# Feed-forward rows of the first pairs prepared one attention step sooner in a fused decoder layer

## The chip, the cores and the metric

The kernel runs on one core of one Trainium2 chip. The metric is device microseconds of the whole program, the median of several runs. A profile is one execution of the same program, recorded by the hardware profiler.

## The reference

One decoder layer over x of shape (16, 128, 256), in float32, with three residual blocks: a mixture of experts, an attention against a context, and a feed-forward block.

```python
x = x + _L0_attn_ref(_layernorm(x, axis=-1), ...)            # mixture of 8 experts, two per token, and a shared one
x = x + _L0_xattn_ref(_layernorm(x, axis=-1), ctx_2048, ...) # softmax(theta(ctx) . phi(x)) . g(x), normalised, relu, out_w
x = x + _L0_ffn_ref(_layernorm(x, axis=-1), L0_ffn_w1, L0_ffn_w2, L0_ffn_w3)
```

The last block is the one whose preparation is moved:

```python
def bitlinear(x, w):
    xn = rmsnorm(x)
    xq = xn + jax.lax.stop_gradient(activation_quant(xn) - xn)   # 127 levels by the row's absolute maximum
    wq = w + jax.lax.stop_gradient(weight_quant(w) - w)          # clip(round(w / mean|w|), -1, 1)
    return jnp.einsum('bsi,oi->bso', xq, wq)
h = jax.nn.silu(bitlinear(x, w1)) * bitlinear(x, w2)             # 256 -> 1024
return bitlinear(h, w3)                                          # 1024 -> 256
```

## The kernel before

The 16 batches of 128 rows are 16 tiles, worked on in 8 pairs (NP = 8). Five engine programs are written out by hand, each a list of instructions in a fixed order; the engines meet only at semaphores. No planner reorders anything, so the order on an engine is the order of the code.

After the experts come ten attention steps, p from -1 to 9 (`for p in range(-1, NP + 2)`, one such loop for each engine). In a step, four pairs are in flight: `ahead` = p + 1 (expert rows added, statistics, the rows normalised), `here` = p (theta, phi and g products, scores, maximum and exponentials), `back` = p - 1 (probabilities scaled, transposed, the product with g, statistics over the pair) and `last` = p - 2 (normalisation, relu, the product with out_w, the residual). What a step does on VectorE (DVE), in this order: L1026 reciprocals of the sums of `back`; L1036 to L1040 statistics of `last`; L960 expert rows of `ahead`; L1056 the second half of the normalisation of `last`, which waits for GpSimd's L591; L1067 g of `here`; L1076 to L1082 statistics of the rows of `ahead`; L1089 maxima of the scores of `here`; L1095 to L1102 statistics of the product of `back`; L1113 the offset of the rows of `ahead`, which ScalarE's L1355 needs; L1124 the residual of `last`.

GpSimd (POOL) has in a step L591 (a power for `last`), L601 (the context added to x for `here`), L605 (a power for `ahead`) and, in the earlier steps, four gathers of expert rows (L516). ScalarE (ACT) has L1310 (scaling the probabilities), L1318 and L1320, L1326, L1331 (relu), L1347 (exponentials), L1355. TensorE (PE) has the products L1560 to L1632 of the four pairs; L1589 are the transposes of the probabilities, L1602 the scores, L1612 the product with g, L1620 that with out_w, L1632 a small one for the statistics.

The feed-forward block is prepared inside these steps. Its three weight matrices are jobs 7, 8 and 9: `round_weights` (DVE L748, 128x2048 float32), then `less_magic` (ACT L1186), then in the next step `clip_weights` (DVE L754). The table `FFN_JOB_AT` names the step of each. The rows of a pair go through `row_stats` (DVE L967, L970), `centre_rows` (POOL L537 to L541), `row_absmax` (DVE L974), `row_scales` (POOL L547 to L558), `transpose_rows_of` (PE L1520) and `rows_back` (ACT L1281). Then comes `up(j)` for tile j (PE L1494: two halves, each two products of 512 columns over two slices of the features), `gate(j)` (ACT L1258), `hidden(j)` (DVE L981), `hidden_absmax(j)` (DVE L986), `squares(j)` (ACT L1269), `hidden_scales` (POOL L564 to L575), `whole_hidden` (ACT L1264), `transpose_hidden` (PE L1506), `hidden_back` (DVE L992 or ACT L1275), `down` (PE L1528), `finish` (DVE L999). After step 9 a loop `ffn_step(n)`, n from 1 to 9, runs this for the remaining pairs, each engine with its own order.

In the kernel before, the rows of pairs 0 and 1 are prepared in steps 7 and 8, those of pair 2 in step 9, and tiles 0 and 1 have their up products in step 8.

## Time and profile before

| What | Value |
|---|---|
| Median of three runs | 313.85 us (312.84 to 316.43) |
| The profiled execution's own time | 313.4 us |
| Its span, from the first to the last instruction | 311.5 us |
| Mean granted TensorE clock | 0.752 |
| Busy: TensorE, VectorE, ScalarE, GpSimd | 193.8, 225.4, 224.5, 145.3 us |

VectorE and ScalarE are the busiest, with 72% of the span each. The attention steps that the change touches lie between 154 and 230 us from the span's start, the feed-forward loop between 230 and 311. All times below are counted from the span's start. In a timeline row stand start, duration, engine, line, operation, operands and count; a number in square brackets is the idle time of the engine before it, with what ended it. TensorE's clock stands as a share of 2.4 GHz: 1.00 or 0.50, and between them where a stretch saw both.

### The profile page before, as it was taken

Reading aid. Unit: us, or ns where it says so; the run is one execution under the profiler, and the core shown is the slowest. Engines: PE = TensorE matmul, PEld = TensorE weight load, DVE = VectorE, ACT = ScalarE, POOL = GpSimd, SP = SyncE. Lnnn points to the kernel's source line nnn. Section 1 sums busy time; section 2 is a strip of 40 time slices with the busy share of each in tenths; the row PEclk is TensorE's granted clock in tenths of the full one; section 3 lists DMA queues with packets and bytes.
Section 4 is the critical chain, followed back from the end, with each engine's and each line's share of the span. In section 5 each row is a group of like instructions: output and inputs, shape, how many; then the busy total and the mean of one; then the engine's idle time right before and its main releaser. Section 6 shows DMA issues by size and latency. Waiting matters only on the chain.

```text
span 311.5 us, 4220 instructions
## 1 busy us (share of the span) xinstructions
PE 193.8 (62%) x1106; PEld 114.5 (37%) x1106; DVE 225.4 (72%) x635; ACT 224.5 (72%) x492; POOL 145.3 (47%) x263
## 2 busy tenths in 40 slices
PE   0861450553457642768978849848567768877853
PEld 0210440342335410454646426533224444434442
DVE  4668679938988786745797889972886896877622
ACT  1577976598887963478767967972557997989772
POOL 6550078110111157777546632483068678675330
PEclk9995565566776775557695885985987998979879
DMA  6999977660043123235456340000000000110011
GB/s 181 341 348 346 179 194 198 212 225 0 0 130 123 36 66 103 68 96 87 83 76 67 71 66 0 1 1 0 2 0 17 22 32 17 35 37 17 17 36 50
DMA packets 24775, 27.87 MB, mean 89 GB/s; under 512 B 3888, under 2 KB 21808, under 8 KB 24752
## 3 DMA queue, kind: packets, MB, share of 16 engines
q1 hardware_dynamic: 22640, 21.81, 23.4%
q0 software_dynamic: 2112, 5.79, 10.3%
q8 instruction: 9, 0.15, 0.2%
q14 instruction: 14, 0.11, 0.1%
HBM read 21.79 MB, written 5.80 MB: 89 GB/s over the span
## 4 chain that ended last, share of the span: by engine, by line
POOL 19%; DVE 18%; PE 18%; issue 15%; ACT 12%; SPq 10%; DMA 6%; POOLq 0%; DVEq 0%; ACTq 0%
POOL raw_region L516 5%; SPq L416 5%; PE bank L1494 4%; DMA x_sb<-in_x_dram 3%; SPq L417 3%; ACT work_region L1149 2%; PE bank L1528 2%; PE bank L1402 2%; DVE work_region L981 2%; ACT work_region L1219 2%; PE bank L1575 2%; ACT work_region L1258 2%; POOL work_region L552 2%; ACT work_region L1227 2%; DVE m L719 1%
## 5 line engine op out<-in xcount | busy, mean ns | idle before, releaser
L1494 PE MATMUL bank<-row_region,work_region 128*128 128x512 bf16 x128 | 37.7, 445 | 3.2 <-DVE work_region L981 3.1
L1402 PE MATMUL bank<-ident,work_region 128*128 128x128 f32 x56 | 15.2, 448 | 35.7 <-ACT work_region L1149 35.7
L516 POOL DMA_INDIRECT raw_region<-expert_rows,tok_slot x32 | 31.4, 980 | 11.8 <-issue 8.9
L1258 ACT ACTIVATE work_region<-bank,work_region 128x512 f32<-128x512 f32 x32 | 22.0, 687 | 18.1 <-PE bank L1494 9.7
L510 POOL TENSOR_TENSOR m<-m,minus_half 128x4 f32<-128x4 f32 x7 | 7.1, 1013 | 50.8 <-DVE m L919 50.8
L981 DVE TENSOR_TENSOR work_region<-bank,work_region 128x512 f32<-128x512 f32 x32 | 21.9, 689 | 10.3 <-ACT work_region L1258 9.6
L1528 PE MATMUL bank<-row_region,work_region 128*128 128x256 bf16 x128 | 20.0, 309 | 6.9 <-DVE work_region L992 4.5
L1402 PEld LDWEIGHTS bank<-ident,work_region 128*128 128x128 f32 x56 | 8.1, 203 | 41.4 <-ACT work_region L1149 41.4
L504 POOL DMA_INDIRECT work_region<-centred_rows,slot_tok x12 | 13.0, 1086 | 21.1 <-DVE slot_tok L835 17.8
L1494 PEld LDWEIGHTS bank<-row_region,work_region 128*128 128x128 bf16 x128 | 13.2, 112 | 23.8 <-issue 14.1
L1264 ACT ACTIVATE work_region<-work_region,magic 128x1024 f32<-128x1024 f32 x16 | 19.6, 1231 | 1.1 <-POOL work_region L573 1.1
L1347 ACT ACTIVATE work_region<-bank,work_region 128x256 f32<-128x256 f32 x32 | 14.7, 472 | 7.5 <-DVE work_region L1089 7.5
L986 DVE TENSOR_REDUCE work_region<-work_region 128x1 f32<-128x1024 f32 x16 | 19.4, 1215 | 0.3
L1528 PEld LDWEIGHTS bank<-row_region,work_region 128*128 128x128 bf16 x128 | 13.1, 108 | 11.8 <-DVE work_region L992 5.3
L999 DVE SCALAR_TENSOR_TENSOR work_region<-bank,work_region,x_sb 128x256 f32<-128x256 f32 x16 | 7.7, 481 | 13.1 <-PE bank L1528 13.1
L1149 ACT ACTIVATE work_region<-work_region,magic,m 128x256 f32<-128x256 f32 x28 | 14.6, 594 | 3.4 <-DVE m L723 3.4
L960 DVE SCALAR_TENSOR_TENSOR x_sb<-raw_region,tok_w,x_sb 128x256 f32<-128x256 f32 x32 | 16.4, 559 | 0.6 <-POOLq L608 0.6
L1269 ACT ACTIVATE work_region<-work_region 128x1024 bf16<-128x1024 f32 x16 | 16.7, 1043 | 0.0
L1506 PE MATMUL bank<-ident_half,work_region 128*128 128x128 f16 x128 | 10.3, 226 | 9.8 <-ACT work_region L1264 9.8
L1310 ACT ACTIVATE work_region<-work_region 128x256 f32<-128x256 f32 x32 | 13.6, 497 | 1.6 <-DVE work_region L1026 1.6
L1219 ACT ACTIVATE work_region<-work_region,magic,m 128x128 f32<-128x128 f32 x28 | 11.5, 489 | 4.0 <-DVE m L887 4.0
L1326 ACT ACTIVATE work_region<-bank 128x512 f32<-128x512 f32 x16 | 9.2, 595 | 7.2 <-PE bank L1589 7.2
(255 smaller groups left out, 605.7 us busy)
## 6 DMA issues: line engine op xcount, KB each, us to landing
digit_region<-in_L_ffn_w_dram SPq DMA_DIRECT2D x3, 1024.0 KB, 8.6
centred_rows<-row_region SPq DMA_DIRECT2D x1, 2080.0 KB, 15.8
x_sb<-in_x_dram SPq DMA_DIRECT2D x4, 512.0 KB, 8.0
digit_region<-in_x_by_feature_dram SPq DMA_DIRECT2D x4, 512.0 KB, 8.7
raw_region<-in_L_attn_Wg_dram SPq DMA_DIRECT2D x1, 2048.0 KB, 13.7
work_region<-in_ctx_dram SPq DMA_DIRECT2D x8, 256.0 KB, 2.8
out_dram<-work_region SPq DMA_DIRECT2D x16, 128.0 KB, 1.7
expert_rows<-raw_region SPq DMA_DIRECT2D x3, 512.0 KB, 3.1
```

What stands on the lines that cost most here:

```text
L516: nc.gpsimd.indirect_dma_start(yg[:, k, j, :], None, y_dram, bass.IndirectOffsetOnAxis(ap=tok_slot[:, k, j:j + 1], axis=0)).then_inc(yg_in ...
L960: nc.vector.scalar_tensor_tensor(out=x_sb[:, j, :], in0=yg[:, k, j, :], scalar=tok_w[:, k, j:j + 1], in1=x_sb[:, j, :], op0=ALU.mult, op1= ...
L981: nc.vector.tensor_tensor(fh[:, j % 4, i * HALF:(i + 1) * HALF], bank[2 * i + 1][:, :], fsg[:, i, :], ALU.mult).then_inc(f_h, 1)
L986: nc.vector.tensor_reduce(fu[:, j // 2 % 2, 1, j % 2:j % 2 + 1], fh[:, j % 4, :], AX.X, ALU.max, apply_absolute_value=True).then_inc(f_ama ...
L1149: nc.scalar.activation(qm[:, n % 2, t, :], xn[:, n % 2, t, :], ACT.Identity, bias=magic[:, 0:1], scale=m1[:, n % 2, 4, t:t + 1]).then_inc( ...
L1219: nc.scalar.activation(hm[:, b, t, :], hn[:, b, t, :], ACT.Identity, bias=magic[:, 0:1], scale=m2[:, b, 10, t:t + 1]).then_inc(e_hm, 1)
L1258: nc.scalar.activation(fsg[:, i, :], bank[2 * i][:, :], ACT.Silu, scale=fx[:, n % 2, 7, q:q + 1]).then_inc(f_sg, 1)
L1264: nc.scalar.activation(fh[:, j % 4, :], fh[:, j % 4, :], ACT.Identity, bias=magic[:, 2:3], scale=fu[:, j // 2 % 2, 8, j % 2:j % 2 + 1]).th ...
L1269: nc.scalar.activation(fsq[:, j % 2, :], fh[:, j % 4, :], ACT.Square, accum_out=fu[:, j // 2 % 2, 0, j % 2:j % 2 + 1]).then_inc(f_sq, 1)
L1402: ins = nc.tensor.transpose(bank[4 + t // 2][:, c:c + P], qm[:, n % 2, t, k * P:(k + 1) * P], ident[:, :])
L1494: ins = nc.tensor.matmul(bank[2 * i + u][:, :], fqT[:, n % 2, q, k, :], up_q[u][:, k, i * HALF:(i + 1) * HALF], start=(k == 0), stop=(k == ...
L1528: ins = nc.tensor.matmul(bank[7][:, j % 2 * H:(j % 2 + 1) * H], fhT[:, j % 2, k * P:(k + 1) * P], down_q[:, k, :], start=(k == 0), stop=(k ...
```

## The change

It moves work by one step, and changes no instruction. The three rounding jobs go from steps 4, 5 and 6 to 3, 4 and 5, and with them ScalarE's part and the clips. The statistics, centring, maxima and scaling of pairs 0 and 1 go from step 7 to step 6 (the scaling of pair 1 from 8 to 7), those of pair 2 from 9 to 8. ScalarE takes both transposed pairs directly after scaling the probabilities. On TensorE the transposes of pair 1 stand beside those of pair 0, and `up(0)`, which stood after L1620, stands ahead of L1612.

```diff
-        FFN_JOB_AT = {4: MOE_JOBS, 5: MOE_JOBS + 1, 6: MOE_JOBS + 2}
+        FFN_JOB_AT = {3: MOE_JOBS, 4: MOE_JOBS + 1, 5: MOE_JOBS + 2}
...
# GpSimd, in a step
+                if p == NP - 1:
+                    row_scales(1)
                 if p == NP:
-                    row_scales(1)
-                if p == NP + 1:
                     centre_rows(2)
...
-                if p == NP - 1:
+                if p == NP - 2:
                     centre_rows(0)
                     centre_rows(1)
                     row_scales(0)
...
# VectorE, ahead of L1056
-                if p == NP - 1:
+                if p == NP - 2:
                     row_stats(0)
                     row_stats(1)
+                if p == NP:
+                    row_stats(2)
...
# VectorE, ahead of L1113
-                if p == NP - 1:
+                if p == NP - 2:
                     row_absmax(0)
                     row_absmax(1)
...
# VectorE, at the end of a step
-                if p == NP + 1:
-                    row_stats(2)
...
# ScalarE
                 if p == NP:
                     rows_back(0)
+                    rows_back(1)
...
                 if p == NP:
-                    rows_back(1)
                     gate(0)
                     gate(1)
...
# TensorE
                 if p == NP:
                     transpose_rows_of(0)
+                    transpose_rows_of(1)
...
                 if p == NP:
-                    transpose_rows_of(1)
+                    pe.wait_ge(a_tvar, NP - 1)
+                    up(0)
...
-                if p == NP:
-                    pe.wait_ge(a_tvar, NP - 1)
-                    up(0)
```

How the instructions stand now is shown at two places. The first is VectorE in step 6, from the maxima of the scores to the residual. L1095 to L1102 are the statistics of the product with g, L1113 is the offset that ScalarE waits for, L754 the clip of a weight matrix. Before:

```order
L1089 TENSOR_REDUCE work_region<-bank 128x2 [waits a_exp,a_s] x2
L1095 BN_STATS work_region<-bank 128x6 [waits a_tx]
L1097 BN_AGGR work_region<-work_region 128x2 [waits a_stps,dve_chain]
L1101 COPY work_region<-work_region 128x1 [waits a_row]
L1102 SCALAR_TENSOR_TENSOR work_region<-work_region 128x1
L1113 SCALAR_TENSOR_TENSOR work_region<-work_region 128x2 [waits dve_chain,a_rstd]
L754 TENSOR_SCALAR row_region<-row_region 128x2048 [waits wi_done]
L1124 SCALAR_TENSOR_TENSOR x_sb<-bank,abias,x_sb 128x256 [waits a_res,a_wo]
```

And in the changed kernel, where the same lines are two numbers further on from L1056 to L1124:

```order
L1091 TENSOR_REDUCE work_region<-bank 128x2 [waits a_exp,a_s] x2
L1097 BN_STATS work_region<-bank 128x6 [waits a_tx]
L1099 BN_AGGR work_region<-work_region 128x2 [waits a_stps,dve_chain]
L1103 COPY work_region<-work_region 128x1 [waits a_row]
L1104 SCALAR_TENSOR_TENSOR work_region<-work_region 128x1
L974 TENSOR_REDUCE work_region<-work_region 128x2 [waits dve_chain,f_c]
L974 TENSOR_REDUCE work_region<-work_region 128x2 [waits f_c]
L1115 SCALAR_TENSOR_TENSOR work_region<-work_region 128x2 [waits a_rstd]
L754 TENSOR_SCALAR row_region<-row_region 128x2048 [waits wi_done]
L1126 SCALAR_TENSOR_TENSOR x_sb<-bank,abias,x_sb 128x256 [waits a_res,a_wo]
```

The two maxima of the feed-forward rows (L974), which wait for GpSimd's centring (semaphore f_c), now stand ahead of the offset of the last pair, one step before they did.

The second place is TensorE in step 8, from the last L1632 of step 7 to the one of step 8. Before:

```order
L1520 MATMUL bank<-ident_half,work_region 128x128 [waits a_exp,f_qm]
L1520 MATMUL bank<-ident_half,work_region 128x128 x3
L1589 MATMUL bank<-ident,work_region 128x128 [waits a_pTsb,a_pn]
L1589 MATMUL bank<-ident,work_region 128x128 x3
L1589 MATMUL bank<-ident,work_region 128x128 [waits a_xout,a_pTsb,a_pn]
L1589 MATMUL bank<-ident,work_region 128x128 x3
L1520 MATMUL bank<-ident_half,work_region 128x128 [waits a_exp,f_qm]
L1520 MATMUL bank<-ident_half,work_region 128x128 x3
L1612 MATMUL bank<-work_region 64x256 [waits a_h2,a_pTsb,a_gsb]
L1612 MATMUL bank<-work_region 64x256 x3
L1620 MATMUL bank<-work_region,out_w 128x256 [waits a_xout,a_relu]
L1620 MATMUL bank<-work_region,out_w 128x256
```

In the kernel before, the eight products of up(0) (L1494) and L1632 follow these. In the changed kernel, from the last L1589 on, it reads:

```order
L1590 MATMUL bank<-ident,work_region 128x128 [waits a_xout,a_pTsb,a_pn]
L1590 MATMUL bank<-ident,work_region 128x128 x3
L1494 MATMUL bank<-row_region,work_region 128x512 [waits f_qT,a_tvar]
L1494 MATMUL bank<-row_region,work_region 128x512 x3
L1494 MATMUL bank<-row_region,work_region 128x512 [waits f_qT]
L1494 MATMUL bank<-row_region,work_region 128x512 x3
L1614 MATMUL bank<-work_region 64x256 [waits a_h2,a_pTsb,a_gsb]
L1614 MATMUL bank<-work_region 64x256 x3
L1622 MATMUL bank<-work_region,out_w 128x256 [waits a_xout,a_relu]
L1622 MATMUL bank<-work_region,out_w 128x256
L1631 MATMUL bank<-work_region 128x2 [waits a_xout,a_st]
```

up(0) has passed the product with g (L1612, now L1614) and that with out_w (L1620, now L1622), and the second pair's transposes stand ahead of L1590.

## Rows read from the trace of the kernel before

**Rows 1.** The page: its first line.

```profile
span 311.5 us, 4220 instructions
```

**Rows 2.** Busy time by stretch: us, TensorE, weight loads, VectorE, ScalarE, GpSimd, clock, DMA.

```profile
198.50:207.30 8.80, 5.67 (x42) 3.68 (x42) 8.13 (x28) 7.11 (x19) 7.27 (x11) 1.00 0.01 2
...
240.30:249.60 9.30, 6.99 (x56) 4.10 (x54) 8.18 (x14) 8.66 (x12) 5.96 (x18) 1.00 0.09 31
249.60:260.40 10.80, 8.44 (x55) 4.70 (x53) 8.10 (x15) 8.78 (x12) 8.63 (x25) 0.84 0.07 24
```

**Rows 3.** Single lines on VectorE: durations min/median/max in ns, first and last start.

```profile
L748 DVE TENSOR_SCALAR digit_region<-digit_region,winv x3: 1272/1891/1896, 169.1 to 191.2; 128x2048 f32<-128x2048 f32 x3
...
L754 DVE TENSOR_SCALAR row_region<-row_region x3: 683/686/687, 186.7 to 205.9; 128x2048 bf16<-128x2048 bf16 x3
...
L974 DVE TENSOR_REDUCE work_region<-work_region x8: 675/685/686, 204.7 to 278.1; 128x2 f32<-128x512 f32 x8
...
L1124 DVE SCALAR_TENSOR_TENSOR x_sb<-bank,abias,x_sb x16: 472/476/484, 155.4 to 226.1; 128x256 f32<-128x256 f32 x16
...
L981 DVE TENSOR_TENSOR work_region<-bank,work_region x32: 678/691/692, 218.8 to 294.5; 128x512 f32<-128x512 f32 x32
```

**Rows 4.** Timeline of VectorE, steps 4 and 6 to the first feed-forward step.

```profile
168.65 0.48 DVE L1056 SCALAR_TENSOR_TENSOR work_region<-bank,work_region 128x256 f32<-128x256 f32 x1 [1.47 <-POOL work_region L591]
...
194.71 1.29 DVE L1089 TENSOR_REDUCE work_region<-bank 128x2 f32<-128x512 f32 x2
...
197.02 0.16 DVE L1113 SCALAR_TENSOR_TENSOR work_region<-work_region 128x2 f32<-128x2 f32 x1 [0.15 <-DVE work_region L1102]
...
199.40 0.74 DVE L967 BATCH_NORM_STATS2 work_region<-x_sb 128x6 f32<-128x256 f32 x2
...
201.26 0.45 DVE L1056 SCALAR_TENSOR_TENSOR work_region<-bank,work_region 128x256 f32<-128x256 f32 x1
...
202.35 1.29 DVE L1089 TENSOR_REDUCE work_region<-bank 128x2 f32<-128x512 f32 x2 [0.31 <-PE bank L1602]
...
215.10 0.43 DVE L1095 BATCH_NORM_STATS2 work_region<-bank 128x6 f32<-128x256 f32 x1 [4.68 <-PE bank L1612]
...
220.76 1.22 DVE L986 TENSOR_REDUCE work_region<-work_region 128x1 f32<-128x1024 f32 x1
...
234.91 0.69 DVE L992 TENSOR_SCALAR work_region<-bank 128x1024 bf16<-128x1024 f16 x1 [0.25 <-PE bank L1506]
```

**Rows 5.** Timeline of GpSimd, steps 6 and 7.

```profile
194.77 0.71 POOL L605 TENSOR_TENSOR work_region<-work_region,minus_half 128x2 f32<-128x2 f32 x1 [4.22 <-DVE work_region L1082]
...
200.93 1.04 POOL L537 TENSOR_TENSOR work_region<-x_sb,work_region 128x512 f32<-128x512 f32 x1
...
203.12 1.04 POOL L537 TENSOR_TENSOR work_region<-x_sb,work_region 128x512 f32<-128x512 f32 x1
```

**Rows 6.** Timeline of TensorE, step 6 to the first feed-forward step.

```profile
187.95 1.11 PE L1566 MATMUL bank<-work_region,phi_w 128*64 128x256 f32 x4
...
198.39 0.65 PE L1566 MATMUL bank<-work_region,phi_w 128*64 128x256 f32 x4 [0.44 <-ACT work_region L1355]
...
202.28 1.09 PE L1612 MATMUL bank<-work_region 128*64 128x256 f32 x8
...
208.75 0.61 PE L1520 MATMUL bank<-ident_half,work_region 128*128 128x128 f16 x4 [3.74 <-POOL work_region L552]
...
213.07 1.98 PE L1612 MATMUL bank<-work_region 128*64 128x256 f32 x8
...
216.14 3.14 PE L1494 MATMUL bank<-row_region,work_region 128*128 128x512 bf16 x8
...
230.07 1.89 PE L1494 MATMUL bank<-row_region,work_region 128*128 128x512 bf16 x8 [0.97 <-DVE work_region L981]
...
236.04 1.91 PE L1528 MATMUL bank<-row_region,work_region 128*128 128x256 bf16 x8
```

**Rows 7.** Timeline of ScalarE, start of step 8.

```profile
207.45 1.70 ACT L1310 ACTIVATE work_region<-work_region 128x256 f32<-128x256 f32 x4 [0.93 <-DVE work_region L1026]
```

## The prediction

> **What bounds the kernel now.** I read the page first: the profiled execution has a span of 311.5 us [rows 1] in a run of 313.4 us, 0.45 below the median of 313.85. Only the stretch from 156 us on can change, so the views that matter are the timelines of the engines there. Steps are named by the program's p; step 6 on DVE starts at 188.04, step 7 at 198.5, step 8 at 207.3, and the feed-forward loop follows.
>
> In steps 3 to 7 DVE has hardly a pause: in step 7 it is busy 8.13 of 8.80 us [rows 2]. In steps 4 and 5 it does pause, 1.47 us before L1056, for POOL, which issues four gathers first [rows 4]. In step 8 the bound moves: ScalarE's L1310 starts at 207.45 [rows 7], TensorE works at the low clock, DVE stands still for 4.68 us until L1612 is done, and and the absolute maximum of the first hidden tile (L986) ends at 220.76 + 1.22 = 221.98 [rows 4, 6]. From there up and down products, gate and product hand over to each other every 9.3 or 10.8 us [rows 2].
>
> **The change part by part.**
>
> *Weights rounded a step sooner.* Three L748, three L1186 and three L754 move from steps 4 to 7 into 3 to 6. In step 3 DVE gets an L748 that has no pause to fall into. Its rows are 1.27, 1.89 and 1.90 [rows 3]; the two long ones run beside POOL's residual addition L601, the short one has POOL idle beside it. In step 3 the L601 is over when L1056 ends, so I take +1.27; 1.89 is the other end. L1186 follows on ScalarE, which waits for DVE there anyway: nothing. The Trainium skill, "SBUF — State Buffer", section "Who interferes with whom", has VectorE's two-port modes and GpSimd exclude each other for a whole instruction; by it the new L748 is short when POOL has finished and long when not, which the three rows bear out. The clip of step 4 (0.69) [rows 3] goes into the pause of 1.47 of step 5: nothing. Step 5 has a round and a clip before and after.
>
> *Row work in step 6.* The round leaves (−1.27), two row_stats come in: in step 7 they take 201.26 − 199.40 = 1.86 [rows 4]. So everything behind them in step 6 is late by 1.27 − 1.27 + 1.86 = 1.86. POOL's L605, at 194.77, then starts at 196.63, and the first centring L537 at 197.4. The two L537 of before start 2.19 apart and last 1.04 [rows 5], so the second ends at 197.4 + 2.19 + 1.04 = 200.6. On DVE both row_absmax (L974, 0.69 each [rows 3]) now stand ahead of L1113, which the ScalarE rows of the next pair (L1355) wait for. L1113 stood at 197.02; with 1.86 it is 198.9, the first L974 ends at 199.6, the second waits for POOL until 200.7 and ends at 201.4. **L1113 is late by 4.4 us**, of which 1.1 is a new wait. Queued behind it: the clip, the residual additions, and L1026, with which step 7 starts.
>
> *Step 7.* DVE gets rid of 1.86 + 1.37 + 0.69 = 3.9 us here, but that is no longer its bound: L1355 ends at about 202.7 and TensorE needs its phi, g, transposes and scores before DVE's L1089. That chain, from L1566 to L1089, took 202.35 − 198.39 = 3.96 us at the high clock and 194.71 − 187.95 = 6.76 at the low one [rows 4, 6]. TensorE has about 2.9 us of nothing before it. In the trace the clock was high to the end of step 7 and low after the pause of 3.74 us before 208.75 [rows 6]; in step 6 it was low too after a pause. So I take the low level: L1089 at 202.75 + 6.76 = 209.5. From L1089 at 202.35 over the exponentials and the table load to L1310 at 207.45 it took 5.1, of which ScalarE stood idle 0.93 for DVE [rows 7]; that leaves 4.17, and L1310 starts at 213.7 instead of 207.45, **6.2 late**. POOL's queue is passed too: L591 of step 7 now stands behind row_scales(0), until about 205.5, and that of step 8 behind row_scales(1) and the residual addition, until about 211. Both end before the chain through TensorE does, so they are hidden; with a fast step 7 they would be what DVE's L1056 waits for next. The Trainium skill, "TensorE: Matmul & The Clock Gate", section "HAM oscillation — how this bites in real kernels", says that idle gaps put the array back to half rate and the next block starts cold; the rows of steps 6 and 8 agree.
>
> *Step 8.* Now the preparations pay: both row transposes are in place, POOL's row_scales(1) no longer ends the wait, and the product up(0) follows the attention transposes. L1310 takes 1.70, the first rows_back 0.6, so up(0) starts at 216.0. TensorE has by then been busy without a long pause since 202.75, and in step 6 the clock came back after a stretch like that, so the high level holds: 1.89 for eight L1494 against 3.14 low [rows 6]. That is 217.9. The last attention product L1612 now stands behind it: 1.09 high (1.98 low), 219.0. On DVE the four statistics (0.96) and two L1124 (0.88 together) stand ahead of the first hidden product, so up(0)'s early end buys nothing by itself: 220.85. Two L981 (1.28 to 1.38) [rows 3] and L986 (1.22) end at 223.35, against 221.98: **+1.4**. Step 8 gives back 4.8 of the 6.2.
>
> *Step 9 and the first feed-forward step.* The same instructions follow 1.4 later. Row_stats(2) (0.99) and the wait for centre_rows(2) are gone from DVE and 2.2 us from POOL, but DVE and POOL wait there for L1258 and for squares, late themselves. What is gained is the wait of down(0), which stood behind POOL's rows: L992 at 234.91 becomes about 236.0, and L1528, at 236.04, about 236.7. **The loop starts 0.65 us late.** Its order is unchanged, so I carry that to the end.
>
> Sum: 1.27 + 0.59 + 2.5 (L974 twice, and the wait) + 1.8 (clock of step 7 and lost pauses) − 4.8 − 0.7 = +0.65. 313.4 + 0.65 = 314.05 in the profiled execution's terms, **314.5 us** by the median. What the unknown ends add: 0.6 if L748 takes 1.89.
>
> **The rivals.** (1) *The clock stays high in step 7.* The pause before it, 2.9 us, is shorter than the 3.74 after which the clock was seen low. L1310 then starts 2.8 sooner, step 8 is no slower, and the loop begins 1.45 + 0.7 = about 2.1 sooner than before, up to 3.4 if up(2), the first product of the loop, runs at the high clock too (1.89 in place of 3.14): 310.5 to 311.7 by the median. POOL's L591 in steps 7 and 8 speaks against the whole of it. 20%.
> (2) *Slower: the clock does not come back in step 8.* The place is up(0) and the L1612 behind it, with DVE queued behind both. Price: 3.14 − 1.89 = 1.25 and 1.98 − 1.09 = 0.9, with 0.62 for the longer L748: 0.65 + 2.8 = 3.4 later, 317.3. It decides if TensorE is at the low level when up(0) starts, as it was at 216.14 [rows 6]. In step 6 it was low from 187.95 to the scores at 194.7 and high at 198.39; step 7 has about ten such microseconds before up(0), with pauses among them, so it is near. 17%.
> (3) *The loop changes its beat.* Its steps alternate between 9.30 us at clock 1.00 and 10.80 at 0.84 [rows 2]. A loop that starts at another moment may have one or two slow steps less or more, 1.5 each: 311.5 to 317.5. 18%, both ways alike.
> (4) *The change is hidden altogether*, since DVE's work in sum is the same: within 0.3 us. The wait for POOL in step 6 speaks against it. It falls into my range.
>
> **How the numbers follow.** My case, with (4), has 45% and its own range is 313 to 316. Eight in ten need the near ends of (1) and (3) and (2) nearly whole: 310.9 to 317.4. A measurement of this kernel can tell about 1%, 3.1 us, from no change. Faster by more needs under 310.7: the far part of (1) and some of (3), 17%. Slower by more needs over 317.0: half of (2), some of (3), and what my sum may have missed on the path of step 6, 18%. Within 1%: 65%.
>
> **What the profile would show.** L748 once before 162 us, 1.27 long. In step 6 a wait of L974 for POOL of about 1.1 us and L1115 (the former L1113) near 201.4. Then a clock of 0.5 in 203 to 211 and 1.00 at up(0), near 216; L1310 near 213.7; L986 ending near 223.4; the first up product of the loop near 238.5. If L1310 starts before 211.5, step 7 ran at the high clock and rival 1 holds. If up(0) takes 3 us, it is rival 2. If the loop starts where I say and the end differs by more than 1 us, it is rival 3. I am wrong in the mechanism if the delay of L1115 is under 3 us or if DVE does not pause in step 7.

## The result: about 0.8% faster, where no change was forecast

The changed kernel takes 312.8 us (median of 20 executions, 310.64 to 315.77); the kernel before, run beside it on the same chip, 315.13 us (20 executions, 312.84 to 317.52). The ratio is 0.9916 with a 95% interval of 0.9886 to 0.9945: 2.65 us less. (The ratio leaves out three executions of the changed kernel that lie more than 1.5% above its fastest; the two medians differ by 2.3 us.) I had forecast 0.65 us more and called it no change, so the forecast was wrong in its direction, though the time lies within its range. The profiled execution of the changed kernel takes 311.09 us, with a span of 308.8 against 311.5 [rows 1]. A ratio below is to the kernel before, run beside the kernel in question.

The first view is the windows of the changed kernel, by step: step 7, then three steps of the feed-forward loop (columns as in [rows 2]).

```profile
201.16:211.68 10.52, 9.98 (x50) 6.38 (x50) 4.77 (x16) 7.05 (x18) 6.90 (x18) 0.60 0.01 2
239.10:248.40 9.30, 6.96 (x56) 4.12 (x54) 8.18 (x14) 8.67 (x12) 7.20 (x21) 1.00 0.10 31
248.40:257.80 9.40, 6.75 (x54) 4.08 (x53) 8.18 (x14) 8.78 (x12) 7.49 (x22) 1.00 0.08 28
257.80:268.60 10.80, 8.34 (x56) 4.83 (x55) 8.09 (x15) 8.67 (x12) 8.50 (x25) 0.84 0.07 24
```

Step 7 is now the long one, 10.52 us at a clock of 0.60 against 8.80 at 1.00 [rows 2]. The loop begins with two short steps instead of one; its second step took 10.80 us at 0.84 before [rows 2].

The second view is VectorE's timeline in the changed kernel, from step 3 to the loop (start, duration, engine, line, operation, operands, count, idle before; L1056 to L1124 of before are L1058 to L1126 here).

```profile
157.46 0.48 DVE L1058 SCALAR_TENSOR_TENSOR work_region<-bank,work_region 128x256 f32<-128x256 f32 x1 [1.07 <-POOL work_region L591]
157.86 1.89 DVE L748 TENSOR_SCALAR digit_region<-digit_region,winv 128x2048 f32<-128x2048 f32 x1
...
199.10 0.69 DVE L974 TENSOR_REDUCE work_region<-work_region 128x2 f32<-128x512 f32 x1 [1.08 <-POOL work_region L537]
199.71 0.15 DVE L1115 SCALAR_TENSOR_TENSOR work_region<-work_region 128x2 f32<-128x2 f32 x1
...
204.46 0.48 DVE L1058 SCALAR_TENSOR_TENSOR work_region<-bank,work_region 128x256 f32<-128x256 f32 x1 [2.29 <-POOL work_region L591]
207.81 1.29 DVE L1091 TENSOR_REDUCE work_region<-bank 128x2 f32<-128x512 f32 x2 [2.49 <-PE bank L1604]
...
218.40 0.43 DVE L1097 BATCH_NORM_STATS2 work_region<-bank 128x6 f32<-128x256 f32 x1 [4.41 <-PE bank L1614]
...
221.68 1.22 DVE L986 TENSOR_REDUCE work_region<-work_region 128x1 f32<-128x1024 f32 x1
...
226.59 0.88 DVE L1126 SCALAR_TENSOR_TENSOR x_sb<-bank,abias,x_sb 128x256 f32<-128x256 f32 x2
227.38 0.68 DVE L974 TENSOR_REDUCE work_region<-work_region 128x2 f32<-128x512 f32 x1
229.11 0.69 DVE L981 TENSOR_TENSOR work_region<-bank,work_region 128x512 f32<-128x512 f32 x1 [1.05 <-ACT work_region L1258]
...
239.11 1.44 DVE L981 TENSOR_TENSOR work_region<-bank,work_region 128x512 f32<-128x512 f32 x2 [0.43 <-ACT work_region L1258]
```

VectorE in the kernel before, from the last residual addition (L1124) to pair 2's first hidden product (the L981 at 240.35):

```profile
225.67 0.88 DVE L1124 SCALAR_TENSOR_TENSOR x_sb<-bank,abias,x_sb 128x256 f32<-128x256 f32 x2
226.46 0.74 DVE L967 BATCH_NORM_STATS2 work_region<-x_sb 128x6 f32<-128x256 f32 x2
...
228.63 0.69 DVE L974 TENSOR_REDUCE work_region<-work_region 128x2 f32<-128x512 f32 x1 [1.15 <-POOL work_region L537]
229.24 1.31 DVE L981 TENSOR_TENSOR work_region<-bank,work_region 128x512 f32<-128x512 f32 x2
...
240.35 1.43 DVE L981 TENSOR_TENSOR work_region<-bank,work_region 128x512 f32<-128x512 f32 x2 [1.28 <-ACT work_region L1258]
```

The attention part is longer, as forecast: L986 ends at 222.90 against 221.98 [rows 4], and the last residual addition at 227.47 against 226.55. But pair 2's first hidden product starts at 239.11, against 240.35 in the kernel before. From the residual to this product it is **11.64 us instead of 13.80**. This stretch, 2.16 us shorter, is the first piece of the gain. The five steps that follow it take 49.4 us instead of 50.7, the second. The last stretch to the end differs by 0.24. The sum is +0.92 − 2.16 − 1.3 − 0.2 = −2.7, the difference of the spans.

The +0.92 is not the price of the attention part, though. This execution reached step 3, ahead of every instruction that the change moves, at 153.99, and the one of the kernel before at 156.19: 2.20 us that the change did not bring. From there to the residual the changed kernel takes 73.48 us against 70.36, 3.1 more. Had it not come sooner, the pair would show 0.5 us gained, not 2.7. What the attention part costs is left to the runs of e8 below.

The third view is TensorE's timeline in the changed kernel, from step 6's end to the loop.

```profile
201.04 1.12 PE L1566 MATMUL bank<-work_region,phi_w 128*64 128x256 f32 x4 [2.78 <-ACT work_region L1356]
...
214.99 2.34 PE L1494 MATMUL bank<-row_region,work_region 128*128 128x512 bf16 x7 [0.22 <-issue]
217.27 1.08 PE L1614 MATMUL bank<-work_region 128*64 128x256 f32 x8
...
226.47 4.50 PE L1494 MATMUL bank<-row_region,work_region 128*128 128x512 bf16 x12
231.51 1.04 PE L1494 MATMUL bank<-row_region,work_region 128*128 128x512 bf16 x4 [0.54 <-DVE work_region L981]
234.46 0.62 PE L1506 MATMUL bank<-ident_half,work_region 128*128 128x128 f16 x8 [1.91 <-ACT work_region L1264]
234.92 0.39 PE L1520 MATMUL bank<-ident_half,work_region 128*128 128x128 f16 x4
235.91 1.05 PE L1528 MATMUL bank<-row_region,work_region 128*128 128x256 bf16 x8 [0.60 <-DVE work_region L992]
237.43 1.67 PE L1494 MATMUL bank<-row_region,work_region 128*128 128x512 bf16 x7 [0.47 <-ACT work_region L1281]
```

Two rows of this stretch in the kernel before stand in [rows 6]: L1494 at 230.07 and eight L1528 at 236.04. The rows around the latter, TensorE in the kernel before:

```profile
234.25 0.62 PE L1506 MATMUL bank<-ident_half,work_region 128*128 128x128 f16 x8 [2.29 <-ACT work_region L1264]
235.67 0.57 PE L1520 MATMUL bank<-ident_half,work_region 128*128 128x128 f16 x4 [0.80 <-POOL work_region L552]
...
237.74 2.59 PE L1494 MATMUL bank<-row_region,work_region 128*128 128x512 bf16 x8
```

Eight L1528 now take 1.05 us at the high clock, where they took 1.91 at the low one [rows 6], and the up product behind them runs at the high clock too.

### The profile page after: what moved, and what is told of

It reads as the page before. It is cut to its first block, busy times and chain, and to the rows that moved or that the text cites. A ratio compares the mean times of both kernels' runs of the same rounds, so it can differ in the third digit from the quotient of the medians.

```text
span 308.8 us, 4212 instructions
## 1 busy us (share of the span) xinstructions
PE 187.3 (61%) x1099; PEld 113.1 (37%) x1106; DVE 224.6 (73%) x635; ACT 224.1 (73%) x492; POOL 144.9 (47%) x263
## 4 chain that ended last, share of the span: by engine, by line
POOL 15%; issue 11%; DVE 10%; PE 9%; ACT 6%; POOLq 0%; DVEq 0%; ACTq 0%
POOL raw_region L516 4%; PE bank L1494 4%; DVE work_region L981 2%; ACT work_region L1269 2%; POOL work_region L537 2%; PE bank L1528 2%; DVE work_region L986 2%; ACT work_region L1258 1%; POOL x_sb L601 1%; PE bank L1590 1%; DVE x_sb L960 1%; ACT work_region L1264 1%; POOL work_region L552 1%; POOL work_region L571 1%; POOL work_region L605 1%
## 5 line engine op out<-in xcount | busy, mean ns | idle before, releaser
L1494 PE MATMUL bank<-row_region,work_region 128*128 128x512 bf16 x121 | 32.7, 417 | 4.8 <-DVE work_region L981 3.0
L1258 ACT ACTIVATE work_region<-bank,work_region 128x512 f32<-128x512 f32 x32 | 22.0, 688 | 14.2 <-PE bank L1494 8.7
L981 DVE TENSOR_TENSOR work_region<-bank,work_region 128x512 f32<-128x512 f32 x32 | 21.9, 690 | 7.6 <-ACT work_region L1258 6.9
L1528 PE MATMUL bank<-row_region,work_region 128*128 128x256 bf16 x128 | 18.9, 297 | 5.8 <-DVE work_region L992 3.4
L1494 PEld LDWEIGHTS bank<-row_region,work_region 128*128 128x128 bf16 x128 | 12.6, 107 | 21.4 <-issue 9.7
L1264 ACT ACTIVATE work_region<-work_region,magic 128x1024 f32<-128x1024 f32 x16 | 19.6, 1230 | 0.9 <-POOL work_region L573 0.8
L986 DVE TENSOR_REDUCE work_region<-work_region 128x1 f32<-128x1024 f32 x16 | 19.4, 1215 | 0.3
L1269 ACT ACTIVATE work_region<-work_region 128x1024 bf16<-128x1024 f32 x16 | 16.7, 1043 | 0.0
L1528 PEld LDWEIGHTS bank<-row_region,work_region 128*128 128x128 bf16 x128 | 12.7, 105 | 10.4 <-DVE work_region L992 4.2
L1506 PE MATMUL bank<-ident_half,work_region 128*128 128x128 f16 x128 | 10.3, 226 | 9.4 <-ACT work_region L1264 9.4
L960 DVE SCALAR_TENSOR_TENSOR x_sb<-raw_region,tok_w,x_sb 128x256 f32<-128x256 f32 x32 | 15.3, 527 | 0.6 <-POOLq L608 0.5
L605 POOL TENSOR_TENSOR work_region<-work_region,minus_half 128x2 f32<-128x2 f32 x8 | 5.7, 713 | 18.9 <-DVE work_region L1084 18.8
L1566 PE MATMUL bank<-work_region,phi_w 128*64 128x256 f32 x32 | 7.2, 539 | 12.0 <-ACT work_region L1356 12.0
```

The lines of the kernel that those rows point to most:

```text
L960: nc.vector.scalar_tensor_tensor(out=x_sb[:, j, :], in0=yg[:, k, j, :], scalar=tok_w[:, k, j:j + 1], in1=x_sb[:, j, :], op0=ALU.mult, op1= ...
L981: nc.vector.tensor_tensor(fh[:, j % 4, i * HALF:(i + 1) * HALF], bank[2 * i + 1][:, :], fsg[:, i, :], ALU.mult).then_inc(f_h, 1)
L986: nc.vector.tensor_reduce(fu[:, j // 2 % 2, 1, j % 2:j % 2 + 1], fh[:, j % 4, :], AX.X, ALU.max, apply_absolute_value=True).then_inc(f_ama ...
L1258: nc.scalar.activation(fsg[:, i, :], bank[2 * i][:, :], ACT.Silu, scale=fx[:, n % 2, 7, q:q + 1]).then_inc(f_sg, 1)
L1264: nc.scalar.activation(fh[:, j % 4, :], fh[:, j % 4, :], ACT.Identity, bias=magic[:, 2:3], scale=fu[:, j // 2 % 2, 8, j % 2:j % 2 + 1]).th ...
L1269: nc.scalar.activation(fsq[:, j % 2, :], fh[:, j % 4, :], ACT.Square, accum_out=fu[:, j // 2 % 2, 0, j % 2:j % 2 + 1]).then_inc(f_sq, 1)
```

## The experiments

Each kernel is one edit of the kernel before or of the changed one. The stretch from the end of the last residual addition to the start of pair 2's first hidden product (L981), the **entry**, is read from each profile. It falls into two parts: from the residual to L1506 (before 7.70, changed 6.99), and from L1506 to that L981 (6.10 and 4.65).

**One part of the change at a time.** The three parts, each put alone into the kernel before.

```diff
# e1
-        FFN_JOB_AT = {4: MOE_JOBS, 5: MOE_JOBS + 1, 6: MOE_JOBS + 2}
+        FFN_JOB_AT = {3: MOE_JOBS, 4: MOE_JOBS + 1, 5: MOE_JOBS + 2}
# e3: GpSimd, then VectorE ahead of L1056 (it leaves the end of step 9)
-                if p == NP + 1:
+                if p == NP:
                     centre_rows(2)
...
+                if p == NP:
+                    row_stats(2)
```

e2 has the other lines of the change for the rows of pairs 0 and 1 on VectorE and GpSimd, without the second transposes' and up(0)'s new places.

> The kernel before with one edit: the three weight jobs are rounded one attention step sooner. Theory of the beat (the change itself costs up to 1 us where it stands, and the gain comes from the feed-forward loop, whose TensorE clock falls less often when the loop is entered from elsewhere): ratio 0.997 to 1.004, since DVE is one round of 1.27 to 1.9 us later in step 3 and as much freer in step 6. Theory of the weights (they hold the gain of the change, as steps 4 and 5 have pauses on DVE that the round can use): 0.990 to 0.994.

> The kernel before with the rows of pairs 0 and 1 prepared one step sooner and nothing else. Theory of the beat: step 6 now holds a round, the row statistics and the wait for GpSimd, so L1310 of step 8 starts 4 to 6 us later and step 8 gives most of it back; ratio 0.998 to 1.012, by the loop's clock. Theory of the rows (they are what makes up(0) possible early): 0.990 to 0.996.

> The kernel before with row_stats(2) and centre_rows(2) moved from step 9 to step 8 and nothing else. Theory of pair 2 (the first step of the loop waits for GpSimd's centring of pair 2, 2.2 us, and moving it takes that wait away): hidden_scales(0) starts at 228.0 in place of 229.74 and the ratio is 0.992 to 0.995. Theory of the beat: most of this is hidden behind gate and squares, ratio 0.995 to 1.000, other only if the loop's clock changes with it.

| Kernel | Ratio (95%) | Entry |
|---|---|---|
| e1, weights | 0.9969 (0.9928 to 1.0011) | 13.65 |
| e2, rows of pairs 0 and 1 | 1.0021 (0.9989 to 1.0053) | 14.86 |
| e3, pair 2 | 0.9865 (0.9824 to 0.9905) | 12.48 |
| e9, the kernel of e3 again | 0.9900 (0.9858 to 0.9941) | 11.66 |

Pair 2 alone brings the whole gain, and perhaps more. e1 and e2 came out about where the theory of the beat had put them; e3 was faster than any of its theories had it (0.992 at the lowest). The profile of e3 is of an execution of 317.47 us, far above that kernel's median of 311.22; I ran the kernel once more, as e9:

> The kernel with the move of pair 2 alone once more, for a profile that can be read beside the others. Theory of pair 2 with the clock: from the end of the last residual to the first product of pair 2 (DVE's L981) it takes 11.5 to 12.5 us in place of 13.8, of which 0.9 comes from the order and the rest from a clock that is still high at down(0); ratio 0.985 to 0.990. Theory that the 0.9865 of the first time was a lucky draw of the loop's beat: 0.991 to 0.996.

**The same from the other side.** Two kernels take one part out of the changed kernel: e8 puts the two calls of pair 2 back to step 9, e4 puts back what the change did to up(0), the second transposes and rows_back(1).

> The changed kernel with row_stats(2) and centre_rows(2) put back into step 9. Theory of pair 2 (the move of pair 2 holds the gain, here as in the kernel with that move alone, 0.9865): the gain is gone, ratio 1.000 to 1.008. Theory that the parts each bring a little and the order of the rest matters too: 0.993 to 0.997.

> The changed kernel with up(0), the transposes and the rows_back of pair 1 put back where they stood in step 8. Theory that the place of up(0) brings nothing by itself, as DVE has the statistics of L1614 and the residual ahead of the first hidden product: 0.990 to 0.995, like the whole change. Theory that up(0) ahead of the last attention product is the gain: 0.998 to 1.004.

Without pair 2's move the gain is gone: e8 measured 1.0031 (1.0000 to 1.0062), entry 13.85. Its profile and that of the changed kernel reach step 8 at the same time (211.53 and 211.68) and end 3.4 us apart, 312.2 and 308.8. So the runs put pair 2's move at 3.6 us (1.0031 to 0.9916), and the two profiles show the same in two pieces, 2.2 in the entry and 1.3 in the five steps. e8 also prices all the rest of the change: about +1.0 us, with an interval from 0 to 2.0, where I had summed +1.4 up to L986. e4 measured 0.9942 (0.9918 to 0.9966), which overlaps the changed kernel's 0.9916; what up(0)'s place is worth stays open. (Its entry, 11.50, and that of e5 below, 10.97, are shorter than the changed kernel's 11.64, and neither kernel is faster: their five steps took 50.6 us with three long ones. The entry alone does not give the time.)

**Which half of pair 2's move.** f4 moves VectorE's row_stats(2) to step 8 and leaves GpSimd's centre_rows(2) where it stood.

```diff
# f4, against the kernel of e3: GpSimd
-                if p == NP:
+                if p == NP + 1:
                     centre_rows(2)
```

> The kernel before with DVE's row_stats(2) alone in step 8, POOL's centre_rows(2) left in step 9. Theory (POOL's queue is what the move frees): hidden_scales and row_scales(2) stand behind the two centrings as before; at most the 0.99 us of statistics leaves DVE, the wait of L974 grows instead, the stretch to pair 2 stays above 13 us and the ratio is 0.997 to 1.00. Rival (the statistics on DVE were the hold-up): the whole gain is there, 11.7 us and a ratio of 0.99.

The ratio is 0.9913 (0.9878 to 0.9949), and the entry 11.70. My theory, that GpSimd's queue had to be freed, fell; the rival holds. GpSimd in the kernel before, then in f4 (L564 is the first instruction of `hidden_scales`):

```profile
227.56 1.04 POOL L537 TENSOR_TENSOR work_region<-x_sb,work_region 128x512 f32<-128x512 f32 x1 [4.44 <-DVE work_region L970]
...
229.74 0.19 POOL L564 TENSOR_TENSOR work_region<-work_region 128x2 f32<-128x2 f32 x1
```

```profile
224.04 0.55 POOL L591 TENSOR_TENSOR work_region<-work_region,minus_half 128x1 f32<-128x1 f32 x1 [9.58 <-DVE work_region L1038]
224.55 1.04 POOL L537 TENSOR_TENSOR work_region<-x_sb,work_region 128x512 f32<-128x512 f32 x1
...
228.54 0.20 POOL L564 TENSOR_TENSOR work_region<-work_region 128x2 f32<-128x2 f32 x1 [1.89 <-ACT work_region L1269]
```

In the kernel before, GpSimd stood idle for 4.44 us ahead of the centring, since VectorE gets to the two statistics (L970) only after the last residual addition. With these done a step earlier, the centring follows L591 directly and is over before ScalarE's squares (L1269) are, so GpSimd waits for those. The residual ends at 226.55 in the kernel before and at 228.01 in f4: L564 came 3.2 us behind it, and comes 0.5 behind it now.

**Order and clock.** Eight extra products of 256 columns (0.6 us for four of them) per loop step, whose results nobody reads, go to two places where TensorE waits.

```diff
+            def keep_busy(n, count):
+                if ffn_pair(n) is not None:
+                    for _ in range(count):
+                        nc.tensor.matmul(bank[4][:, n % 2 * H:(n % 2 + 1) * H], ones_bf[:, :], up_q[0][:, 0, 0:H],
+                                         start=True, stop=True)
...
                     down(2 * last + 1)
+                keep_busy(n, 4)
                 if back is not None:
                     transpose_hidden(2 * back)
+                keep_busy(n, 4)
```

e6 is the kernel before with them, e7 the changed kernel, e10 the kernel of e3.

> The kernel before with 8 more products of 256 columns in each step of the feed-forward loop, 4 ahead of transpose_hidden and 4 behind it, where TensorE waits for ScalarE and GpSimd; their results go to a free half of a bank and nobody reads them. Theory of the clock (the loop's long steps of 10.8 us are long because the clock has fallen in them): the granted clock in the loop is 1.00 throughout, every step takes 9.3 to 9.5 us, the ratio is 0.984 to 0.990. Theory that they are long for another reason, or that the added products cost what they bring: 0.997 to 1.005.

> The changed kernel with the same 8 products in each loop step. Theory of the beat (the gain of the change is that its loop sees fewer steps with a low clock): same time as the kernel before with these products, within 0.3%. Theory of pair 2 (the gain lies ahead of the loop): it stays 0.5 to 1.3% faster than the kernel before with them.

> The move of pair 2 alone, with the 8 added products in each loop step, so that the clock is the same high one with and without the move. Order alone is then worth about 0.9 us: against the kernel before with these products (0.9899) ratio 0.986 to 0.988. If the move is worth its full 3 to 4 us without the clock too: 0.976 to 0.980. If it is worth nothing without the clock: 0.989 to 0.991.

f1 has them in the first loop step alone, with the old order; f2 the same with pair 2 moved; f3 in every step but the first, with the old order.

> The kernel before with the eight extra 256-column products (their results are read by nobody) in the first loop step alone. Theory (order and clock both): from the end of the last residual addition to pair 2's first hidden product it takes about 12.4 us instead of 13.8, because L1528 and the up product behind it run at the high clock (1.05 and 1.9 instead of 1.91 and 2.6); the loop behind it keeps its long steps, so the end comes about 1.3 us sooner, ratio about 0.996. Rival (the order alone did it): 13.8 as before, the clock at L1528 costs nothing, ratio 1.00.

> The kernel before with pair 2 made ready a step sooner, and the eight extra products in the first loop step alone. Theory: 11.5 to 11.7 us from the last residual addition to pair 2's first hidden product, as without the extra products (11.66), since the clock there is high already; the ratio is then that of pair 2 alone, about 0.99. Difference to the same products in the kernel before: 0.8 us of that stretch and 0.3% of the time. Rival (the clock alone did it): both kernels with extra products take the same from the residual to pair 2, and their times agree.

> The kernel before with the extra products in every loop step but the first. Theory: 13.8 us to pair 2 as before, then steps of 9.3 us each instead of two or three of 10.3 to 11.0; 2 to 3 us sooner, ratio about 0.992. Rival (the loop's long steps come from how it is entered): the first long step stays long or another takes its place, ratio 1.00.

| Kernel | Ratio (95%) | Residual to L1506 | L1506 to L981 | L1528 x8 |
|---|---|---|---|---|
| before | 1 | 7.70 | 6.10 | 1.91 |
| changed | 0.9916 (0.9886 to 0.9945) | 6.99 | 4.65 | 1.05 |
| f1 | 0.9960 (0.9930 to 0.9990) | 7.70 | 6.07 | 1.91 |
| f3 | 0.9855 (0.9818 to 0.9892) | 7.70 | 6.11 | 1.92 |
| e6 | 0.9899 (0.9851 to 0.9946) | 7.71 | 4.66 | 1.04 |
| e9 | 0.9900 (0.9858 to 0.9941) | 7.00 | 4.66 | 1.05 |
| f2 | 0.9829 (0.9789 to 0.9869) | 7.00 | 4.66 | 1.05 |
| e7 | 0.9870 (0.9828 to 0.9911) | 6.86 | 4.66 | 1.05 |
| e10 | 0.9836 (0.9778 to 0.9894) | 7.01 | 4.66 | 1.05 |
| e11 (below) | 0.9922 (0.9886 to 0.9957) | 7.05 | 5.39 | 1.89 |

The table separates two things. The **order** is worth 0.70 us, all of it ahead of L1506, and only with the moved rows. ScalarE's L1264, which L1506 waits for, shows how; the kernel before, then the changed one:

```profile
227.52 0.69 ACT L1258 ACTIVATE work_region<-bank,work_region 128x512 f32<-128x512 f32 x1 [0.58 <-issue]
...
232.95 1.24 ACT L1264 ACTIVATE work_region<-work_region,magic 128x1024 f32<-128x1024 f32 x1 [0.27 <-POOL work_region L573]
```

```profile
233.17 1.23 ACT L1264 ACTIVATE work_region<-work_region,magic 128x1024 f32<-128x1024 f32 x1
```

Of the 0.70, 0.27 is this last wait for GpSimd's L573, which is gone. The rest came by the bank: VectorE's L981 starts 1.64 us behind the residual instead of 2.69, and with it the up product behind it.

The **clock** is worth up to 1.44: L1506 to L981 is 4.66 us in every profile with a high clock at L1528, with the old order too (e6), and 5.4 to 6.1 in every one with a low clock. How much depends on how long it stays low: in e11 seven of the L1494 behind L1528 took 1.68 us, at the high clock again, and the piece took 5.39; in f1 all eight took 2.51, and it took 6.07. The wait of the row transposes for GpSimd, 0.80 us before L1520, is still there in e6 (0.37 behind the extra products) and costs nothing: the row is at 4.66 all the same.

The runs agree as far as they go. Without extra products in the steps behind the entry the move of pair 2 is worth 0.9 to 1.4% (e3, e9, f4; e8 against the changed kernel; f1 against f2). With them in every step and a high clock throughout it is worth 0.3% (e6 against e7) and 0.6% (e6 against e10), where the order's 0.70 us would be 0.2%; the intervals of these three overlap.

f1 missed its expectation: its ratio is the 0.996 that I had written, but its entry is 13.77 and not 12.4, so the figure came without its reason. f2's entry is as expected; its distance to f1 is 1.3% where I had 0.3%. The products do not by themselves hold the clock at the entry; f1 and e6 have the same instructions up to that point, and one was low and one high there. TensorE's line L1528 in f1 and in e6:

```profile
236.02 1.91 PE L1528 MATMUL bank<-row_region,work_region 128*128 128x256 bf16 x8
```

```profile
237.34 1.04 PE L1528 MATMUL bank<-row_region,work_region 128*128 128x256 bf16 x8
```

What speaks for the order as a cause of the clock is the count over all profiles, one for each kernel: with the old place of pair 2 it was high at L1528 in 1 of 7 (before, e1, e2, e8, f1, f3 low; e6 high), with the new place in 8 of 11 (e4 and e11 low, e3 between). Extra products stand ahead of L1528 in six of these; without them it is 0 of 5 and 4 of 7. So the move seems to make the high level likelier. That is a count of few and not a mechanism; why stays open.

In the rest of the loop the products do what they are for: in e6, e7, e10, e12 and f3 each of the five steps takes 9.3 or 9.4 us. These are the windows of e6 (columns as above):

```profile
240.30:249.60 9.30, 8.04 (x64) 4.81 (x62) 8.18 (x14) 8.66 (x12) 7.15 (x21) 1.00 0.10 31
249.60:259.00 9.40, 7.86 (x64) 4.78 (x62) 8.18 (x14) 8.78 (x12) 7.49 (x22) 1.00 0.08 28
```

The second step had been 10.80 us at 0.84 [rows 2]: busier by 8 products, shorter by 1.4 us. f3, which keeps the slow entry of 13.81, still measured 0.9855, so the loop's long steps are a loss of their own. Not all of it is kept: behind the five steps the last stretch took 21.8 to 22.7 us in these five kernels, against 20.3 to 20.5 in the kernel before and the changed one (and 22.6 to 22.9 in e1, e3, f1 and f4, so the products are not shown to be the cause).

**The wait of step 6.** e5 is the changed kernel with both L974 behind L1115, so that ScalarE's rows of the last pair need not wait for GpSimd (the + lines stand directly behind L1115).

```diff
-                if p == NP - 2:
-                    row_absmax(0)
-                    row_absmax(1)
...
+                if p == NP - 2:
+                    row_absmax(0)
+                    row_absmax(1)
                 if p - 1 in FFN_JOB_AT:
```

> The changed kernel with the two row_absmax of step 6 behind the offset L1115 in place of ahead of it, so that ScalarE's rows of the last pair no longer wait for GpSimd's centring. Theory that the 2.5 us of L974 and its wait are on the path through steps 7 and 8: L1356 of step 6 starts about 2.2 us sooner and the kernel is 1 to 2 us faster than the changed one, ratio 0.984 to 0.989. Theory that GpSimd's queue (L591 behind row_scales) or the low clock of step 7 takes the place of that wait: 0.990 to 0.993.

It measured 0.9911 (0.9877 to 0.9945), the same as the changed kernel. ScalarE in e5, then in the changed kernel:

```profile
203.21 1.70 ACT L1310 ACTIVATE work_region<-work_region 128x256 f32<-128x256 f32 x4 [2.65 <-DVE work_region L1026]
```

```profile
201.37 1.71 ACT L1310 ACTIVATE work_region<-work_region 128x256 f32<-128x256 f32 x4 [0.38 <-DVE work_region L1026]
```

The rows (L1356) now follow the exponentials at once, at 199.46, but VectorE, which still waits 1.01 us in the second L974, has not reached L1026 yet, and ScalarE stands idle for 2.65 us behind them. The wait had only moved to the next instruction. That the times agree does not price it at nothing, though: in e5's profile step 7 took 8.77 us at 0.81 instead of 10.52 at 0.60, and its five loop steps 50.6 us instead of 49.4. What either owes to the edit is not shown.

**Together.** e11 has weights and pair 2 moved, without the rows of pairs 0 and 1; e12 is e11 with the extra products.

> The parts of the change that cost nothing where they stand: the weights a step sooner and pair 2 a step sooner; the rows of pairs 0 and 1 and up(0) stay. If the parts add: 0.9969 and 0.9865 give 0.983. If the rows of pairs 0 and 1 are needed for the gain, 0.990 or more. Either way it should beat the whole change (0.9916), as that carries step 6's wait of DVE for GpSimd.

> The same with the 8 added products in each loop step. All loop steps at 9.3 us, and the order's 0.9 us: ratio 0.981 to 0.985, with a smaller spread between executions (before: 5 us, here 2 us). If the added products and the move fight for the same pause, no better than the one without them.

e11 measured 0.9922 (0.9886 to 0.9957) and had a low clock at L1528 (1.89). It was to beat the whole change and did not: the two parts do not add. e12 has the lowest time of the study: 309.44 us, 0.9804 (0.9757 to 0.9850), against 0.9916 for the change. Whether its weights add anything to f2's 0.9829 can't be told.

## Why the prediction was wrong

- *L748 in step 3, +1.27, other end 1.89.* Here it took 1.89: it followed L1058, which had just waited for GpSimd. The Trainium skill, "SBUF — State Buffer", section "Who interferes with whom", has a two-port instruction of VectorE and one of GpSimd shut each other out for a whole instruction; the trace agrees, as L748 was long beside GpSimd's work in all three steps (mean 1893 ns). Of the eight profiles with the weights moved, six had 1.89 in step 3 and two 1.27 (e4, e5), where VectorE came late enough for GpSimd's L601 to be over. Steps 3 to 5 together took 31.84 to 32.46 us with the old place of the weights, 33.79 to 33.84 with the new and the long L748, and 33.04 and 33.29 with the short one. So both ends occur, and the longer one more often. VectorE in e5:

```profile
160.39 1.27 DVE L748 TENSOR_SCALAR digit_region<-digit_region,winv 128x2048 f32<-128x2048 f32 x1
```

- *Step 6, L1113 later by 4.4, with a new wait of 1.1.* The wait was 1.08. L1115 started at 199.71, 2.7 later than L1113 [rows 4], under the 3 that I had set as a limit. That limit was set on the wrong scale, as executions do not reach step 3 at one time (153.99 here, 156.19 before). Counted from the start of step 3 it was 4.9 later, with the longer L748 in it; counted from the start of step 6 (187.79 and 188.04) it was 2.94, where 3.1 was forecast.
- *Step 7 at the low clock.* So it was: TensorE paused 2.78 us before L1566, and the window shows 0.60. L1310 came 12.2 us behind L1115, forecast 12.3. L1058 waited 2.29 us for L591, but TensorE had no pause from 201.04 through L1604, and VectorE then waited another 2.49 us for that: hidden, as forecast. The Trainium skill, "TensorE: Matmul & The Clock Gate", section "HAM oscillation — how this bites in real kernels", has a block after an idle gap start cold; step 7 agrees. What I had wrong is the other side: that the kernel before runs step 7 in 8.8 us at the high clock. Nine profiles are of kernels with the same instructions up to step 8. Three (before, e9, f2) took 8.8 us for step 7, the other six 10.9 to 12.3, at 0.64 to 0.77. In those six TensorE paused about 3.3 us at the end of step 6 and was low soon behind it. TensorE in e6, where L1640 is L1632 of before:

```profile
195.17 0.58 PE L1640 MATMUL bank<-work_region 128*128 128x2 f32 x2 [3.34 <-DVEq L1104]
```

- *Step 8 gives back 4.8.* L1310 to L986's end took 11.0 us against 14.5 before, 3.5 given back. I had taken 1.89 for up(0), all high; seven of its eight took 2.34, and the transposes ahead of it 1.93 at the low clock. L986 ended 0.92 later instead of 1.4, but that is luck: from step 3 to there it took 68.91 us against 65.79, 3.1 more and 1.7 above the forecast: 0.6 by the longer L748, the rest mostly by this step. Against the six profiles just named, which took 68.2 to 69.0, it is between 0.1 less and 0.7 more. By the runs of e8 the attention part costs about 1.0, so the sum up to here was near for the median and not for the pair of executions that it was worked out on.
- **The step that failed is step 9 and the first feed-forward step: −0.7 taken, −2.16 measured.** I wrote that VectorE and GpSimd "wait there for L1258 and for squares, late themselves", and so counted nothing for the statistics (0.99) and the wait (1.15) that leave VectorE. The overlap was not there: in the kernel before the first L1258 of tile 2 ended at 228.21, 1.0 us before VectorE got to L981, and squares ended at 226.94, 2.8 before GpSimd's L564. Both engines were late by their own queues. VectorE's L981 of tile 2 frees the bank for the up product of tile 3: L981 moved from 2.7 to 1.6 us behind the residual, twelve L1494 ran through, GpSimd no longer held L1264 (0.27), and L1506 came 0.70 sooner. By the runs the move of pair 2 was worth 3.6 us, where my sum had 0.7. The gain that I did count, down(0)'s wait for GpSimd, was worth nothing where the clock was high (e6); at the low one no run separates it. And I had carried the low clock of L1528 (1.91) over as if it were a property of the place. It is up to 1.44 us of the stretch.
- *The loop carried unchanged.* Also wrong, though named as rival 3: the order of the loop is the same and its beat was not. In the four kernels with pair 2 moved, an entry of 11.64 to 11.70 and no extra products behind it (changed, e9, f2, f4) the five steps take 49.4 to 49.6 us, with two long ones among them, and so they do in e11. In e4 and e5, with pair 2 moved too, they take 50.6 with three, and in e3's execution 52.3 with four. In the five with the old order and none of them there (before, e1, e2, e8, f1) they take 50.6 to 50.9, with three. So the shorter beat often comes with the move, and not always.

Rival 1 (clock high in step 7) did not come, rival 2 (clock low in step 8) came in part, rival 3 in its good half. None of the three holds the entry, the largest piece. The time of 312.8 lies in the range because the range was made wide for other reasons: luck, not my sum.

## What to carry over

A short piece of work at the end of a queue is priced by what stands behind it on the other engines, not by its own length: 1 us of statistics after the last residual kept a bank, GpSimd's centring and ScalarE's rounding waiting, and its move was the whole gain of the change. Never carry a duration of TensorE over from the trace without asking at which clock it was taken and whether the edit alters the pauses around it. And before moving work to shorten a loop, fill its pauses once with products that nobody reads: here this alone gave 1.0 to 1.5% (e6, f3), about as much as the whole change or more.

## What the hardware showed that I had not expected

Eight more products of 256 columns in a loop step, 1.2 us of added TensorE work, made the step 1.4 us shorter, since with them the granted clock was 1.00 instead of 0.84. The same eight in the first step alone left the clock low there (L1528 1.91 us in f1), and the same instructions up to that point ran high in e6: at this place the level differs between kernels that are alike until then. So it does in step 7: the same instructions took 8.8 us in three profiles and 10.9 to 12.3 in six. And executions reach step 3, which no edit touches, at 153.6 to 157.3 us in the 18 profiles, so that a single pair of profiles shows a gain of this size only stretch by stretch, and the whole of it only by many runs.
